# Order of channels, keys and values beside the gathers, banks of the last turned E, and fills

### What is the reference?

```python
x = x + dcn_v2(group_norm(x))       # offsets and masks by a 3x3 convolution, 9 taps, bilinear samples
t = x.reshape(4, 256, 64)
t = t + attention(layer_norm(t))    # 8 heads of 32, softmax; projection, LN, gated feed-forward, LN
t = t + recurrent(layer_norm(t))    # 256 steps: gates i, g, o from x_t and h; state c and output h
# step:  i, f, o = sigmoid(x_t U + h V); g = tanh(x_t U + h V)
#        c_new = h * c + i * g ;  h_new = o * tanh(c_new)
```

### Which lines change?

The diff does five things. (1) The fills ahead of the offset convolution go from 4096 to 3072 columns. (2) In a batch `keys_queries` comes ahead of the gathers, one batch later than before, and `channels` and `values` behind them; VectorE copies the queries ahead of `sampled`. (3) ET has four slots in place of two; the turned E of units 5, 6 and 7 goes to b_s1, b_c1 and b_s0; the turns of units 5 and 6 come together, and that of 7 ahead of the weighing of 5; one fill in place of two. (4) The heads of images 0 and 1 go to one bank and those of 2 and 3 to the other, copied to O with one instruction each. (5) Of the steps ahead of the cell's input, the one at offset 28 fills 512 columns in place of 1536.

```diff
-KEYS_AT = (4, 7, 10)
+KEYS_AT = (6, 9)
-COLS_GROUPS = 4096
+COLS_GROUPS = 3072
-        ET = sb("ET", [P, 2, HALVES, P])
+        ET = sb("ET", [P, UNIT_RING, HALVES, P])
+        b_et_last = {5: b_s1, 6: b_c1, 7: b_s0}
-            return (b_et if m else b_s1 if u in (5, 7) else b_et_first)[:, 0:N]
+            return (b_et if m else b_et_last.get(u, b_et_first))[:, 0:N]
...            # turn_probs
                 elif m == 0 and i >= 5:
-                    pe.wait_ge(et_sb, i - 1)
-                    pe.wait_ge(e_inv, 4)
+                    pe.wait_ge(e_inv, i - 1)
...            # weigh
-                dst = b_pv if m else b_pv_last if b == B - 1 else b_pv_first
-                if m == 0 and u == NU - HG:
-                    pe.wait_ge(e_inv, NU - HG)
+                dst = b_pv if m else b_pv_last if b >= B // 2 else b_pv_first
+                if m == 0 and u == NU // 2:
+                    pe.wait_ge(e_inv, 3)
...            # the loop over batches on TensorE
                     tokens(TOKENS_AT.index(j))
+                if j in KEYS_AT:
+                    keys_queries(KEYS_AT.index(j))
+                if j >= 1:
+                    for g in range(BATCH * (j - 1), BATCH * j):
+                        gather(g)
                 if j in CHANNELS_AT[:-1]:
                     channels(CHANNELS_AT.index(j))
                 if j in VALUES_AT:
                     values(VALUES_AT.index(j))
-                if j >= 1:
-                    for g in range(BATCH * (j - 1), BATCH * j):
-                        gather(g)
-                if j - 1 in KEYS_AT[:-1]:
-                    keys_queries(KEYS_AT.index(j - 1))
...            # the last units
-            for u in range(4, NU):
-                if u >= NU - 2:
-                    fill(COLS_EARLY, b_x)
-                turn_probs(0, u)
-                weigh(0, u - 1)
-            weigh(0, NU - 1)
+            turn_probs(0, 4)
+            weigh(0, 3)
+            pe.wait_ge(e_inv, 5)
+            fill(COLS_EARLY, b_et_last[6])
+            turn_probs(0, 5)
+            turn_probs(0, 6)
+            weigh(0, 4)
+            turn_probs(0, 7)
+            weigh(0, 5)
+            weigh(0, 6)
+            weigh(0, 7)
...
-                    pe.wait_ge(o_early, HG)
+                    pe.wait_ge(o_early, 1)
...
-                    fill(COLS_EARLY if g < start(0) + NARROWED or g == start(0) + CELL_INPUT - 1 else MOST, b_cell[1])
+                    fill(COLS_EARLY if g < start(0) + NARROWED or g >= start(0) + CELL_INPUT - 2 else MOST, b_cell[1])
...            # ScalarE, turned
-                if i >= 2:
-                    act.wait_ge(pv_mm, i - 1)
+                if i >= UNIT_RING:
+                    act.wait_ge(pv_mm, i - UNIT_RING + 1)
...            # ScalarE, keys_out moves to the batch of KEYS_AT, ahead of values_out
...            # VectorE
+                if last == BATCH - 1 and j - 1 in KEYS_AT:
+                    first_queries(KEYS_AT.index(j - 1))
                 if last == BATCH - 1 and j in TOKENS_AT:
                     sampled(TOKENS_AT.index(j))
...
-                if last == 0 and j - 3 in TOKENS_AT:
-                    first_queries(TOKENS_AT.index(j - 3))
...
+            def heads_of(images, src, units):
+                dve.wait_ge(pv_mm, units)
+                return nc.vector.tensor_copy(O[:, :, :, images],
+                                             src[:, 0:HG * P].rearrange("p (g b t) -> p g t b", g=HG, b=B)[:, :, :, images])
...
-            for hg in range(HG):
-                heads_early(hg)
-            heads_last()
+            heads_of(slice(0, B // 2), b_pv_first, NU // 2).then_inc(o_early, 1)
+            heads_of(slice(B // 2, B), b_pv_last, NU).then_inc(o_done, HG)
```

More of the change, by code:

```diff
@@ L584, in weigh @@
                         mm = nc.tensor.matmul(dst[r, P * hg + TT * b:P * hg + TT * (b + 1)],
-                                              V[:, b, half, c], ET[:, i % 2, half, TT * h:TT * (h + 1)],
+                                              V[:, b, half, c], ET[:, i % UNIT_RING, half, TT * h:TT * (h + 1)],
                                               start=(half == 0), stop=(half == HALVES - 1), skip_group_check=True)
@@ L864, in turned @@
                 act.wait_ge(et_mm, i + 1)
-                if i >= 2:
-                    act.wait_ge(pv_mm, i - 1)
-                nc.scalar.copy(ET[:, i % 2, :, :].rearrange("p h q -> p (h q)"), turned_bank(m, u)
+                if i >= UNIT_RING:
+                    act.wait_ge(pv_mm, i - UNIT_RING + 1)
+                nc.scalar.copy(ET[:, i % UNIT_RING, :, :].rearrange("p h q -> p (h q)"), turned_bank(m, u)
                                ).then_inc(et_sb, 1)
@@ L885, in _ @@
                         channels_out(CHANNELS_AT.index(j))
+                    if j in KEYS_AT:
+                        keys_out(KEYS_AT.index(j))
                     if j in VALUES_AT:
                         values_out(VALUES_AT.index(j))
-                    if j - 1 in KEYS_AT[:-1]:
-                        keys_out(KEYS_AT.index(j - 1))
             keys_out(2)
```

### Where does the old version spend its time?

One profiled execution on the slowest core, in us unless ns is written; L12 is line 12 of the kernel. 1 busy time (PEld: TensorE's weight loads), 2 busy tenths in 40 slices (PEclk: granted clock), 3 DMA queues, 4 the chain that ended last, 5 costly groups with the idle time before them and its releaser, 6 DMA issues.

```text
span 384.0 us, 15270 instructions
## 1 busy us (share of the span) xinstructions
PE 364.0 (95%) x5880; PEld 194.9 (51%) x5880; DVE 239.1 (62%) x1234; ACT 225.2 (59%) x1073; POOL 56.5 (15%) x124
## 2 busy tenths in 40 slices
PE   8999999899999999999999999999999999999996
PEld 2576765454554455445645554554455455543332
DVE  3388665645656666666666666757675666664443
ACT  2496664615854785477548655864686478544342
POOL 3101001311211220122011211211121112110000
PEclk9999999999999999999999999999999999999999
DMA  8000000000000000000000000000000000000000
GB/s 253 15 2 5 12 15 15 14 2 3 3 4 3 7 3 2 3 7 4 3 3 5 5 2 5 4 4 3 5 4 3 3 7 3 3 2 6 3 2 4
DMA packets 4806, 4.33 MB, mean 11 GB/s; under 512 B 3837, under 2 KB 4286, under 8 KB 4734
## 3 DMA queue, kind: packets, MB, share of 16 engines
q1 hardware_dynamic: 4432, 2.84, 2.7%
q10 hardware_dynamic: 302, 0.52, 0.4%
HBM read 2.57 MB, written 0.26 MB: 7 GB/s over the span
## 4 chain that ended last, share of the span: by engine, by line
PE 67%; DVE 15%; ACT 11%; issue 6%; DMA 1%; DVEq 0%; ACTq 0%
PE bank L758 18%; PE bank L394 12%; PE bank L546 9%; DVE bank L1290 6%; PE bank L563 5%; DVE H L1300 5%; ACT bank L934 4%; ACT bank L927 4%; PE bank L461 4%; PE bank L584 4%; PE bank L451 3%; PE bank L422 2%; ACT E L859 2%; PE bank L655 1%; PE bank L689 1%
## 5 line engine op out<-in xcount | busy, mean ns | idle before, releaser
L394 PE MATMUL bank<-FB 128*128 128x512 bf16 (+3 forms) x490 | 141.1, 369 | 1.2 <-DVE FB L956 1.2
L758 PEld LDWEIGHTS bank<-H,VW 64*32 64x32 f32 x3060 | 52.1, 106 | 104.9 <-DVE H L1300 103.1
L927 ACT ACTIVATE bank<-bank 64x8 f32<-64x8 f32 x256 | 37.6, 147 | 87.8 <-PE bank L758 84.6
L758 PE MATMUL bank<-H,VW 64*32 64x4 f32 x3060 | 74.3, 176 | 11.9 <-DVE H L1300 1.5
L1290 DVE TENSOR_TENSOR_SCAN bank<-bank,SU 64x12 f32<-64x12 f32 x256 | 48.5, 189 | 49.9 <-ACT bank L927 47.3
L1300 DVE SCALAR_TENSOR_TENSOR H<-TO,bank 64x4 f32<-64x4 f32 x256 | 40.7, 159 | 44.8 <-ACT bank L934 34.1
L394 PEld LDWEIGHTS bank<-FB 128*128 128x128 bf16 x490 | 38.7, 99 | 22.1 <-issue 4.2
L371 POOL TENSOR_SCALAR E<-E,rinv 128x256 f32<-128x256 f32 x62 | 29.8, 480 | 126.1 <-DVE rinv L1092 126.1
L934 ACT ACTIVATE bank<-bank 64x4 f32<-64x4 f32 x256 | 38.4, 150 | 15.9
L931 ACT ACTIVATE TO<-bank 64x4 f32<-64x4 f32 x256 | 43.8, 171 | 6.3
L1284 DVE SCALAR_TENSOR_TENSOR SU<-H,bank 64x4 f32<-64x4 f32 x256 | 41.2, 161 | 9.1
(11 more groups left out here) (123 smaller groups left out, 311.1 us busy)
## 6 DMA issues: line engine op xcount, KB each, us to landing
AW<-in_attn_w SPq DMA_DIRECT2D x1, 768.5 KB, 8.2
DW<-in_dcn_w SPq DMA_DIRECT2D x1, 576.0 KB, 6.7
X<-in_x_fm SPq DMA_DIRECT2D x1, 256.0 KB, 3.3
X<-in_x_fm ACTq DMA_DIRECT2D x1, 256.0 KB, 5.5
T<-T0T SPq DMA_DIRECT2D x16, 16.0 KB, 1.8
Y<-YT SPq DMA_DIRECT2D x16, 16.0 KB, 1.8
out_dram<-OUT SPq DMA_DIRECT2D x8, 32.0 KB, 1.4
CW<-in_conv_w SPq DMA_DIRECT2D x1, 243.5 KB, 4.0
```

Source lines behind the costliest of these rows:

```text
L394: nc.tensor.matmul(idle[:, 0:n], FB[:, 0:P], FB[:, 0:n], start=True, stop=True)
L758: mm = nc.tensor.matmul(gate_out(m, gate, r, slice(B * s, B * (s + 1))), VW[0:C, gate, r], H[0:C, (STEPS * m + s - 1) % RING, :], start=Fa ...
L927: nc.scalar.activation(GT[:, :, 1:3].rearrange("p b g -> p g b"), b_cell[m % 2][0:C, 0:2 * P].rearrange("p (g s b) -> p g s b", g=2, b=B)[ ...
```

### How long did it take before?

| what | value |
|---|---|
| time, median of 3 (lowest to highest) | 384.88 us (384.58 to 385.8) |
| the profiled execution, its own time | 385.77 us |
| its span in the profile | 384.0 us |
| PE (TensorE matmul) busy | 364.0 us, 95% |
| DVE (VectorE), ACT (ScalarE), POOL (GpSimd) busy | 239.1, 225.2, 56.5 us |
| chain that ended last | PE 67%, DVE 15%, ACT 11%, issue 6% |

### What was predicted before the run?

TensorE was taken to bound the kernel up to 87 us, with the 256 recurrent steps untouched after. Savings of 0.43 + 0.8 + 0.85 + 0.3 = 2.4 us from 384.88 us gave 382.5 us, range 381.4 to 384.0.

### What happened to the run time?

The kernel needs nearly the same time, 0.44% less.

| | before | after |
|---|---|---|
| time, median of 6 | 385.25 us (384.56 to 385.8) | 383.27 us (382.64 to 395.2) |
| ratio of after to before | | 0.9956, 95% interval 0.9943 to 0.997 |
| the profiled execution, its own time | 385.77 us | 382.99 us |
| its span | 384.0 us | 381.2 us |

What follows compares the result with a forecast made beforehand.

Steps and rivals of the forecast that it cites:

- Sampling: Turns of channels for the first two images: moved behind the gathers, they no longer wait 0.42 and 0.41 us; 0.8 us saved.
- Start: Fills ahead of the offset convolution: two fewer start it 0.86 us sooner, worth about 0.43 us if it begins at half speed.
- Last units: Turned E of units 5 to 7: own banks bring the last weighing 0.9 us sooner, less 0.05 for the wider O copy.
- Cell input: Ahead of the cell's input: two fills fewer, 0.46 us, of which 0.3 us counts between LN3 and its turning.
- what is saved ahead of 87 us comes off the whole: The 256 recurrent steps: untouched by the diff, so whatever shortens the first 87 us shortens the whole time equally.
- The way to slower that was named: Offset convolution: without two fills the clock stays at 1.2 GHz, its 4.5 us double, about 386.5 us; chance of slower 0.06.

### Why was the prediction right in direction and nearly in size, and where it was not?

The forecast was 382.5 us with a range of 381.4 to 384.0 and a chance of 0.82 of faster by over 0.3%; measured were 383.27 us from 385.25, ratio 0.9956, inside the range. The main cause of the measured gain is the new order in the sampling stage: channels now follow the gathers, so that TensorE no longer waits for the normalised tokens. Alone, that edit took 1.28 us off the trace up to the recurrence and kept it (384.23 us against 385.13, ratio 0.9975; 1.3 us between the quicker executions of both, 383.84 and 385.11).

The prediction was a sum of four terms, 2.4 us in all. Term by term:

- **Sampling, 0.8 us forecast, 1.28 measured: mechanism right, size too small.** It counted only the two waits that the profile names, 0.42 and 0.41 us. Turning the matrix A and turning the channels (each turn is a transpose on TensorE) took 2.32 us from start to start before and 1.67 us in the new order, for two images 1.3 us. The start-to-start time holds 0.23 us for each image that the idle time in the row does not; what TensorE does in it no run shows.
- **Start, 0.43 us forecast, near nothing measured: this step failed.** It took the profiled execution of before for the usual one: fills of 0.43 us, TensorE's clock at 1.2 GHz till 9.7 us. By the times, which fall into two groups, that is the rarer start: 26 of 44 executions of the kernel before lie in the lower group. In the traces of lower times the clock is at 2.4 GHz already behind the average; eight fills then take 1.89 us and end 0.7 us ahead of the normalised input, and taking two out frees only idle time. The edit alone gave 385.11 against 385.13 us. In the others it may help: with this edit alone three of the four times in the upper group were near 385.6 us, where the upper group of before is near 386.2. But in the one trace of such a start with six fills (the kernel after with one memset more at VectorE's start) the first weight product came 0.06 us sooner than before: the convolution began 0.96 us sooner, but the clock rose later in it, and it took 5.42 us in place of 4.52. How much the edit is worth in such a start stays open. (The 1.34 us by which the trace of after led at the first weight product is the difference between the two starts, not the work of the fills.)
- **Last units, 0.85 us forecast, 0.83 measured at the projection (ahead by 2.60 us at the turn of unit 4 and by 3.43 at the projection): right.** The turned E of units 5 to 7 has banks of its own, and three copies of ScalarE follow each other without a gap; only that of the last unit still waits, 0.26 us, until its E is turned. The copy of O took 0.29 us in place of 0.27.
- **Cell input, 0.3 us forecast, 0.28 measured (ahead by 3.43 us at the projection, by 3.71 at the turned input): right.** The turn of the input, at 83.08 us, now follows at once on the third layer norm, complete at 83.02 us, where 0.34 us lay between them before. This is read from the trace of after; no run changed these fills alone.
- **Not in the forecast: about 0.6 us lost again in the recurrence.** It held that what is saved ahead of 87 us comes off the whole since the steps are untouched; this step of it failed. But the change has one instruction less on VectorE ahead of them (two copies of O for three). At steps that lie about 19 apart or a multiple of it VectorE is held for some 0.2 us with nothing that the profile shows it to wait for, and the count of instructions ahead sets which of these steps grow long and by how much. In the kernel before such a step is 0.04 to 0.14 us over its usual length; after the change four steps take 1.35 us in place of 1.14 (one of them in place of 1.28). Over all steps that are longer in either trace the difference is 0.64 us. With only the banks changed the same steps are long, and the kernel was at 384.91 us against 385.13, although the stage itself had gained 0.83 us. With one instruction added to VectorE's list, as a second copy of O or as a memset right at the start, the steps are short again (recurrence 293.33 and 293.29 us, 293.79 in after; a drift, spread evenly over the steps, that no run explains hides part of the 0.64).

The cleanest pair of traces is that of after and of the kernel before with only the two fills at the start taken out, as both have the high clock from the start: the first step's write of H comes 2.46 us sooner in after (84.78 and 87.24), the recurrence takes 0.60 us longer (293.79 and 293.19), and the two executions took 382.99 and 384.88 us, 1.89 apart. The terms as measured, 0 + 1.28 + 0.83 + 0.28 less 0.6, give 1.8 us; the medians say 1.98 (both medians mix the two starts; the quicker executions alone went from about 384.6 to 382.9 us, 1.7, the others from 385.7 to 383.6, 2.1). The way to slower that was named, a clock that stays low through the whole convolution, did not come: with six fills the convolution took 4.47 us in after and 5.42 in the one trace with a late clock. That the total came out close is in part luck: a term too high and one left out met one too low.

The Trainium skill, "Runtime: NRT & Kernel Launch", section "Instruction fetch mechanics", says that each engine's instructions are refilled in blocks of 16 KiB by transfers of its own and that the cost of a boundary is mostly hidden. The traces agree in part. The page of the profile has two queues of instruction transfers: 46 packets with 0.75 MB on queue 8, 16 KB each, and 26 with 0.21 MB on queue 14, which is 8 KB each. In after a packet of queue 14 moves within 0.8 us of the end of each of the six held steps, at 151.0, 171.8, 214.8, 237.0, 259.2 and 345.8 us (steps 57, 75, 112, 131, 150, 226), and in before at each of its five (132.4, 197.2, 240.0, 324.8 and 377.0 us). Others come about 19 steps apart where no step is long (at 193.8 and 279.8 us in after), so most are hidden indeed; but in a chain as tight as this one some show, with up to 0.2 us each. The times of packets are to 0.2 us. Queue 14 has further packets between these, and no row says which engine a packet is for. So that the holds are refills of VectorE is inferred from the shift by one instruction, the spacing and these packets; no run shows the refill itself as what VectorE waited for.

### What carries over to other kernels?

Take the worth of a removed wait from the start-to-start times of the work around it, not from the idle time in its row. Before a term is built on TensorE's clock in the first microseconds, look at more than one execution: times in two groups (here 385.1 and 386.2 us) are a reason to look for two starts, as one trace shows only one of them. And where the rest of a kernel is a long tight chain, compare its total and its single steps between the two traces: an edit that only adds or removes an instruction ahead of it moved about 0.6 us here, and one dummy instruction in an idle place made the long steps short again.

### What did the runs show of the hardware?

- **Two starts of one program.** With the same instructions TensorE ran the fills behind the average at 0.43 us each (1.2 GHz) in some executions and at 0.24 us (2.4 GHz) in others. Five of the eight traces have the high level there; in three (before, the new order alone, one memset more) it comes only about the start of the convolution or within its first 2 us. Ahead of these fills stood nine fills (3.4 to 4.0 us) and a gap of 0.4 to 1.1 us, and neither tells the two apart: 4.02 and 0.39 us in after, 4.02 and 0.44 with one memset more. The granted clock in the profile is 1.0 in either. With eight fills the total falls into two groups, 385.1 and 386.2 us; that they are the two starts is inferred, as seven of the eight profiled executions fit and that of the new order alone (low level, 384.45 us) lies between. The Trainium skill, "TensorE: Matmul & The Clock Gate", Part 1, says that the point of the rise varies from run to run and costs under 1% of a typical span; the runs agree, with 0.3%.
- **Holds of VectorE.** They stand at the same steps in every kernel with the same count of VectorE's instructions: 38, 94, 131, 206 and 251 in five traces (1234 instructions), 57, 75, 112, 131, 150 and 226 in three (1233), about 19 steps apart (some 21 us) or a multiple of it, and somewhat more in the last quarter. A hold need not show where it happens. In step 112 of after the row has no "issue"; the write of H only begins 0.39 us after the start of its tanh on ScalarE:

```profile
213.87 0.15 ACT L939 ACTIVATE bank<-bank 64x4 f32<-64x4 f32 x1
214.26 0.16 DVE L1297 SCALAR_TENSOR_TENSOR H<-TO,bank 64x4 f32<-64x4 f32 x1 [0.43 <-ACT bank L939]
```

Before, the same pair was 0.18 us apart:

```profile
217.26 0.15 ACT L934 ACTIVATE bank<-bank 64x4 f32<-64x4 f32 x1
217.44 0.16 DVE L1300 SCALAR_TENSOR_TENSOR H<-TO,bank 64x4 f32<-64x4 f32 x1 [0.22 <-ACT bank L934]
```

The view puts the idle time down to ScalarE, whose tanh had ended at 214.02 us, 0.24 us before.
- **A drift.** Between traces whose steps are the same instructions the recurrence differed by up to 0.5 us in 293, spread evenly (292.85 to 293.33 us in the five with 1234 instructions). Its cause is open.
